# A decoder layer's expert dispatch by gathering instead of scattering rows, and query and key levels on ScalarE

## The diff under test

The 18 MB table of slots and its fill are gone. A table of 1 + T rows (row 0 is zero) takes the rows in their own order: `a3` stores each group of 512 rows as it is normalised, and `sl` stores the eight numbers beside each row. For the inverse list (row by slot) VectorE makes one-hot tiles in four sets (56 x 128 lanes, 56 x 72 tiles, and the row number's two parts times the latter) and TensorE sums 56 products of 128 x 144. In `mo` GpSimd gathers each block's rows, three indirect DMAs a block, by that list. In `qd` ScalarE makes the levels from PSUM, and VectorE casts them, after the dots of its step instead of before.

```diff
-        xs_d = scratch("rows_by_slot", (SLOTS, ROW))
+        TILES = -(-CAP // P)
+        h1_d = scratch("zero_row_then_h1_rows", (1 + T, ROW))
...
-                    sp.dma_start(xs_d.rearrange("(p a) d -> p a d", p=P), zeros[:, :].unsqueeze(1).broadcast_to([P, SLOTS // P, ROW])).then_inc(zeroed, 16)
+                    sp.dma_start(h1_d[0:1, :], zeros[0:1, :]).then_inc(zeroed, 16)
...
-                        if p + 1 < NPAIR:
+                        if p + 1 < NPAIR and products_first:
                             products_of((p + 1) * UN + i)
                         for b in range(i * NB // UN, (i + 1) * NB // UN):
                             dots_of(p, b)
+                        if p + 1 < NPAIR and not products_first:
+                            products_of((p + 1) * UN + i)
...
-                        dve.wait_ge(mm_done, m + 1)
-                        if m >= 2:
-                            dve.wait_ge(moved, m - 1)
-                        V.tensor_scalar(lv[:, m % 2, 0:hi - lo, :], psum[:, 2 * (m % 2):2 * (m % 2) + hi - lo, :], col("off_qkv"), col("c_qkv"),
-                                        ALU.add, ALU.mult).then_inc(lv_ready, 1)
+                        dve.wait_ge(lv_ready, m + 1)
+                        V.tensor_copy(qk[:, oc, lo * D:hi * D], lv[:, m % 2, 0:hi - lo, :].rearrange("p a n -> p (a n)")).then_inc(moved, 1)
...
-                        act.wait_ge(lv_ready, m + 1)
-                        S.copy(qk[:, oc, lo * D:hi * D], lv[:, m % 2, 0:hi - lo, :].rearrange("p a n -> p (a n)")).then_inc(moved, 1)
+                        act.wait_ge(mm_done, m + 1)
+                        if m >= 2:
+                            act.wait_ge(moved, m - 1)
+                        S.activation(lv[:, m % 2, 0:hi - lo, :], psum[:, 2 * (m % 2):2 * (m % 2) + hi - lo, :], ACT.Identity,
+                                     bias=col("low_qkv"), scale=col("c_qkv")).then_inc(lv_ready, 1)
...
+                    def store_h1(g):
+                        sp.wait_ge(hn_ready, g + 1)
+                        sp.dma_start(h1_table[:, g * LG:(g + 1) * LG, 0:D], h1[:, g * LG:(g + 1) * LG, :]).then_inc(h1_out, 16)
...
+                    sp.wait_ge(written, 1)
+                    sp.dma_start(h1_table[:, :, D:ROW], about).then_inc(about_out, 16)
+                    sp.wait_ge(about_out, 16)
...
-                    pool.wait_ge(written, 1)
-                    for g in range(TT):
-                        for k in range(2):
-                            pool.indirect_dma_start(out=xs_d[:, :], out_offset=bass.IndirectOffsetOnAxis(ap=slot_w[:, g, k:k + 1], axis=0),
-                                                    in_=h1_row[:, g, :], in_offset=None, bounds_check=SLOTS - 1,
-                                                    oob_is_err=False).then_inc(tp, 16)
-                    pool.wait_ge(tp, 16 * TT * 2)
...
+                    for c in range(SETS3):
+                        pe.wait_ge(hot, c + 1)
+                        for i in range(c * PER_SET, (c + 1) * PER_SET):
+                            last = PE.matmul(psum[:, 1, 0:2 * E * TILES], lane_hot[:, i, :], row_hot[:, i, :, :].rearrange("p a n -> p (a n)"),
+                                             start=(i == 0), stop=(i == NP3 - 1))
...
+                    for c in range(SETS3):
+                        these = slice(c * PER_SET, (c + 1) * PER_SET)
+                        V.tensor_tensor(lane_hot[:, these, :], lane_b[:, these].unsqueeze(2).broadcast_to([P, PER_SET, P]),
+                                        lanes_b[:, :].unsqueeze(1).broadcast_to([P, PER_SET, P]), ALU.is_equal)
+                        ch.link(V.tensor_tensor(tile_hot[:, these, :], tile_b[:, these].unsqueeze(2).broadcast_to([P, PER_SET, E * TILES]),
+                                                tiles_b[:, :].unsqueeze(1).broadcast_to([P, PER_SET, E * TILES]), ALU.is_equal))
+                        for part_no in range(2):
+                            done = V.tensor_tensor(row_hot[:, these, part_no, :], tile_hot[:, these, :],
+                                                   parts_of[:, part_no, these].unsqueeze(2).broadcast_to([P, PER_SET, E * TILES]), ALU.mult)
+                        done.then_inc(hot, 1)
...
+                    dve.wait_ge(table_done, 1)
+                    ch.link(V.tensor_copy(low_row[:, :], psum[:, 1, E * TILES:2 * E * TILES]))
+                    V.tensor_tensor(row_of_slot[:, :], psum[:, 1, 0:E * TILES], low_row[:, :], ALU.add)
...
-                    whole, rest = rows_of(xs_d, e, q)
-                    sp.dma_start(xg[:, u, 0:BT - 1, :], whole).then_inc(g_in[u], 16)
-                    sp.dma_start(xg[0:tile_rows(q, BT - 1), u, BT - 1, :], rest).then_inc(g_in[u], 16)
...
+                def tokens(b):
+
+                    pool.wait_ge(t_mm, b * BT + BT)
+                    pool.wait_ge(about_read, b * BT + BT)
+                    for t in range(BT):
+                        n, tile = tile_rows(b % BLOCKS, t), b // BLOCKS * TILES + b % BLOCKS * BT + t
+                        pool.indirect_dma_start(out=xg[0:n, b % 2, t, :], out_offset=None, in_=h1_d[:, :],
+                                                in_offset=bass.IndirectOffsetOnAxis(ap=row_of_slot[0:n, tile:tile + 1], axis=0),
+                                                bounds_check=T, oob_is_err=False).then_inc(g_in[b % 2], 16)
+                tokens(0)
                 for b in range(NBK):
                     q, u = b % BLOCKS, b % 2
+                    if b + 1 < NBK:
+                        tokens(b + 1)
```

More of the change, by code:

```diff
@@ L154, in decoder_kernel @@
         CAP = math.ceil(T * 2 / E * 1.25)
-        SLOTS = E * CAP
-        xs_d = scratch("rows_by_slot", (SLOTS, ROW))
+        TILES = -(-CAP // P)
+        h1_d = scratch("zero_row_then_h1_rows", (1 + T, ROW))
         base_d = scratch("x_plus_h1_rows", (T + BT * P, D))
@@ L219, in _ @@
                     ch.link(V.tensor_scalar(col("off_" + name), t8[:, 0:1], -0.5, 0.5, ALU.mult, ALU.add))
+                    ch.link(V.tensor_scalar(col("low_" + name), col("c_" + name), 0.5, -0.5, ALU.mult, ALU.add))
                 @block.gpsimd
@@ L579, in piece, with in_order @@
                 return p + (NPAIR if i >= len(PIECES) else 0), PIECES[i % len(PIECES)]
-            def in_order(products_of, dots_of):
+            def in_order(products_of, dots_of, products_first):
                 for m in range(UN):
@@ L617, in dots_of @@
                         last.then_inc(d_mm, 1)
-                    in_order(products_of, dots_of)
+                    in_order(products_of, dots_of, True)
                 @block.vector
@@ L637, in _ @@
                     dve.wait_ge(cleared, 1)
-                    in_order(products_of, dots_of)
+                    in_order(products_of, dots_of, False)
                 @block.scalar
@@ L1710, in decoder_kernel @@
         arg = sb("top_experts", [P, TT, 2], F32, L3)
-        slot_w = sb("slots_to_write", [P, TT, 2], I32, L3)
+        row_of_slot = sb("row_of_slot_by_tile", [P, E * TILES], I32, L3)
         expert_no = sb("expert_number", [P, 1], F32, L3)
@@ L1723, in decoder_kernel @@
         h1, about = h1_row[:, :, 0:D], h1_row[:, :, D:ROW]
+        h1_table = h1_d[1:1 + T, :].rearrange("(p g) d -> p g d", p=P)
         earlier_p = sb("ones_where_row_before", [P, P], F32, L3a)
@@ L1776, in decoder_kernel @@
             with phase("a3", "w", "pr", "wb", "w2", "io", "pp", "wm", "wv", *[f"x{i}" for i in range(RING)], "ln", "xm", "xv", "qm", "qv", "km", "kv", "vm", "vv",
-                       "sm", "sr", "ex", "et", "am", "av", "om", "or", "bd", "hn", "rm", "rv", "lm", "lv", "var", "std", "o", "ch", "cs") as (block, (
+                       "sm", "sr", "ex", "et", "am", "av", "om", "or", "bd", "hn", "rm", "rv", "lm", "lv", "var", "std", "o", "ho", "ch", "cs") as (block, (
                     w_in, p_in, wb_in, wb2_in, iota_done, prj_ready, w_mm, w_moved, xi0, xi1, xi2, xi3, ln_ready, xt_mm, xt_moved, q_mm, q_moved, k_mm, k_moved, v_mm, v_moved,
                     s_mm, s_ready, exp_done, et_ready, av_mm, ao_moved, o_mm, o_read, base_done, hn_ready, r_mm, r_moved, l_mm, l_moved,
-                    var_done, std_done, rows_out, chs, steps)):
+                    var_done, std_done, rows_out, h1_out, chs, steps)):
                 x_in = (xi0, xi1, xi2, xi3)
@@ L1814, in _ @@
                     sp.dma_start(router[:, :, :], a["L0_ffn_router_weight"].rearrange("(k p) e -> p k e", p=P)).then_inc(wb2_in, 16)
+                    def store_h1(g):
+                        sp.wait_ge(hn_ready, g + 1)
+                        sp.dma_start(h1_table[:, g * LG:(g + 1) * LG, 0:D], h1[:, g * LG:(g + 1) * LG, :]).then_inc(h1_out, 16)
                     for g in range(NG3):
+                        if g >= 1:
+                            store_h1(g - 1)
                         sp.wait_ge(base_done, g * LG + LG)
@@ L1820, in _ @@
```

(73 more changed lines are left out.)

## The computation

```python
# self-attention, levels of q, k, v and the scale of the dots
qkv = fq_floor(fq_floor(h) @ fq_round(w_qkv))       # floor(x / s), s a power of two from max|x|
dots = fq_floor(einsum('bhnd,bhmd->bhnm', q, k) * temp)   # needs max|dots| before the levels
...
# experts: each row goes to its two best experts, at most cap = 1120 rows for one expert
top_p, top_i = top_k(softmax(x @ router_weight), 2); top_p = top_p / sum(top_p)
order = argsort(exp_idx, stable=True); within = arange(N * K) - offsets[sorted_exp]
dst = where(within < cap, sorted_exp * cap + within, E * cap)
xt = zeros((E * cap, 512)).at[dst].set(x[order // K], mode='drop').reshape(E, cap, 512)
fc2 = einsum('ecf,efh->ech', gelu(einsum('ech,ehf->ecf', xt, moe_w1)), moe_w2)
out = h1 + zeros(N, 512).at[padded_tid].add(fc2 * padded_probs)
```

## The kernel as it stood

| | us |
|---|---|
| median of 3 runs (range) | 4235.66 (4234.53 to 4238.19) |
| the profiled execution's own time | 4238.76 |
| its span | 4236.8 |
| mean granted TensorE clock | 0.877 |
| PE, DVE, ACT, POOL busy | 3414.0, 2515.7, 1629.3, 873.8 |
| `qd`: first to last instruction | 290 to 511 |
| the 56 scatters: first to last issue | 3260.2 to 3330.9 |
| first load of token rows, first weight load for `mo` | 3339.1, 3340.2 |
| in `mo`, 3460 to 4110 (650 us): PE busy, DVE busy, ACT busy | 650.00, 242.94, 233.44 |
| fill of the slot table with zeros, issued at 128.2: to landing | 52.0 |
| scatter of 128 rows: issue to landing, median | 2.7 |

### One profiled run, no edit

How to read it: one execution, slowest core, us unless ns; L and a number is a source line. 1 busy time by engine, 2 the same in 40 slices (tenths; PEclk the granted TensorE clock), 3 DMA queues, 4 the chain that set the end, 5 groups by cost and what they waited for, 6 DMA issues and landing times. The chain is left out here.

```text
span 4236.8 us, 76941 instructions
## 1 busy us (share of the span) xinstructions
PE 3414.0 (81%) x30914; PEld 2544.5 (60%) x30914; DVE 2515.7 (59%) x3831; ACT 1629.3 (38%) x3064; POOL 873.8 (21%) x710
## 2 busy tenths in 40 slices
PE   0787753269656999999999999959993399999994
PEld 0343331146325788888888888735552299999993
DVE  8669879979873555555555555537764133333333
ACT  2222269968122343343444344322221233333333
POOL 0000012200000443343443344320112311111110
PEclk9999775555687999999999999969996699999997
DMA  4500033333032000110100110031101433333325
GB/s 154 184 1 1 9 111 107 95 92 95 12 140 88 21 29 29 43 43 29 30 29 29 47 39 29 10 74 31 41 21 55 177 91 87 87 84 84 84 44 153
DMA packets 140175, 276.56 MB, mean 65 GB/s; under 512 B 43464, under 2 KB 43464, under 8 KB 135776
## 3 DMA queue, kind: packets, MB, share of 16 engines
q1 hardware_dynamic: 124208, 239.60, 18.0%
q0 software_dynamic: 14592, 30.44, 4.1%
q10 hardware_dynamic: 1072, 2.10, 0.2%
HBM read 158.02 MB, written 102.23 MB: 61 GB/s over the span
## 5 line engine op out<-in xcount | busy, mean ns | idle before, releaser
L1636 DVE TENSOR_REDUCE arena<-psum 112x4 f32<-112x1504 f32 x256 | 441.6, 1725 | 531.0 <-PE psum L1455 531.0
L1359 POOL TENSOR_TENSOR arena<-arena 125x896 f32<-125x896 f32 x128 | 269.8, 2108 | 830.6 <-ACT arena L1599 637.5
L1599 ACT ACTIVATE arena<-psum 125x1792 f32<-125x1792 f32 x192 | 320.3, 1668 | 160.7 <-PE psum L1469 160.7
L1367 POOL TENSOR_TENSOR arena<-arena 125x896 f32<-125x896 f32 x128 | 269.7, 2107 | 221.2 <-ACT arena L1599 216.2
L2389 POOL DMA_INDIRECT x_plus_h_rows<-arena x72 | 114.6, 1592 | 731.1 <-DVE arena L2560 726.7
L2550 DVE TENSOR_TENSOR gelu_T_rest<-arena,gelu_T_high 128x384 fp32r<-128x384 f32 (+1 forms) x192 | 104.7, 547 | 269.0 <-ACT gelu_T_high L2496 269.0
L2411 PE MATMUL psum<-tokens_T_high,w_high 128*128 128x384 f32 (+1 forms) x768 | 255.4, 333 | 1.6 <-DVE tokens_T_rest L2525 1.6
L2413 PE MATMUL psum<-tokens_T_high,w_rest 128*128 128x384 f32 (+1 forms) x768 | 254.8, 332 | 0.0
L2412 PE MATMUL psum<-tokens_T_rest,w_high 128*128 128x384 f32 (+1 forms) x768 | 254.5, 331 | 0.0
L821 ACT ACTIVATE arena<-arena,scales 112x224 bf16<-112x224 uint8 x512 | 239.7, 470 | 2.1
L760 PE MATMUL psum<-arena 64*112 64x224 bf16 x512 | 79.2, 410 | 191.3 <-DVE arena L780 178.6
(11 more groups left out here) (361 smaller groups left out, 8813.2 us busy)
## 6 DMA issues: line engine op xcount, KB each, us to landing
arena<-L_ffn_moe_w SPq DMA_DIRECT2D x16, 2048.0 KB, 10.8
arena<-ctx SPq DMA_DIRECT2D x16, 1500.0 KB
rows_by_slot<-arena SPq DMA_DIRECT2D x1, 18200.0 KB, 52.0
arena<-x SPq DMA_DIRECT2D x14, 1024.0 KB, 13.2
arena<-arena SPq DMA_DIRECT2D x16, 896.0 KB, 7.0
arena<-x_after_attn SPq DMA_DIRECT2D x32, 448.0 KB, 16.3
dots_ints<-arena SPq DMA_DIRECT2D x16, 784.0 KB, 4.8
arena<-dots_ints SPq DMA_DIRECT2D x16, 784.0 KB, 5.5
```

Source lines behind the costliest of these rows:

```text
L1359: G.tensor_tensor(some_exps[:, r, :, :], prob[:, t, :, 0:NS], prob[:, t, :, NS:2 * NS], ALU.add).then_inc(paired, 1)
L1367: G.tensor_tensor(some_exps[:, 0, :, :], some_exps[:, 0, :, :], prob[:, 1, :, s * NS:(s + 1) * NS], ALU.add).then_inc(paired, 1)
L1599: S.activation(prob[:, t, :, :], score_psum(MC, 2 * NS), ACT.Exp, scale=SCALE2).then_inc(exp_done, 1)
L1636: return V.tensor_reduce(rmx[:, i // 2, i % 2, :], score_psum(HALF, HC), axis=AX.X, op=ALU.max).then_inc(r_free, 1)
```

## A guess before measuring

The prediction took VectorE as the limit in `qd`, TensorE after the change, and the scatters as holding 80 us after the slots. It summed 4235.7 - 26 - 45 = 4165 us, between 4142 and 4192.

## Measured

The edit saved 2.3% of the run time.

The changed kernel takes 4138.56 us (median, 4132.82 to 4141.95), beside 4236.92 us before: a ratio of 0.9767, 95% interval 0.975 to 0.9784. The profiled execution has a span of 4137.4 us, 99.4 less than before.

| stretch | before us | after us | change |
|---|---|---|---|
| start to the first VectorE operation of `qd` | 290.04 | 290.84 | +0.8 |
| `qd`, to VectorE's first operation behind it | 221.65 | 169.80 | -51.9 |
| from there to the start of `sl` | 2734.92 | 2735.93 | +1.0 |
| start of `sl` to the first expert product | 111.45 | 59.96 | -51.5 |
| first expert product to the end | 878.74 | 880.87 | +2.1 |

The account below looks back on a forecast made before the run.

Parts of the forecast that it names:

- the two places: `qd`, forecast to gain 26 us, and the stretch after the slots are known, where the scatters ran, forecast to gain 45.
- the dispatch: From slots to experts: scatters hold 80 us; one-hot elements about 20, short operations 3, store 10; about 35 come back, 45 gained.
- the forecast 26: Gain in `qd`: 0.55 us in each of 42 full steps, about as much in 14 half steps; 31 at best.
- TensorE as the new limit at 2.7 us a step: In `qd`, TensorE needs 1.90 us for the piece and twice 0.40 for dots; VectorE falls from 3.3 to 2.4 to 2.7.
- steps at the lower clock: In `qd`, some steps at the lower clock reduce the counted gain from 31 us at best to 26.
- The price of the cast: In `qd`, VectorE's cast of 1024 elements out of SBUF, estimated at 0.4 to 0.7 us.
- The clock: In `qd`, TensorE's granted clock of 0.89 should rise as its gaps close.
- Off the path: Zero fill, `a3` row stores and `mo` gathers were to add nothing; gathers have tens of microseconds a block.
- The slower ending: In `mo`, gathers queued on GpSimd with the adds arrive late: 4 us in each of 23 blocks, about 4257; slower 0.03.

## Afterwards

### Why the prediction was wrong

The kernel became 98.4 us faster (4236.92 to 4138.56 us, ratio 0.9767, 0.975 to 0.9784); I had forecast 71 us, 4165 us in a range from 4142 to 4192. The direction, the two places and the account of the dispatch were right. In the phase of query and key levels the gain, 51.9 us, was twice the forecast 26, because the forecast had the wrong limit for the step after the change and no term for a wait that disappears.

**The main cause.** About half of the gain is the phase of query and key levels, from 221.7 to 169.8 us. VectorE held it. (A step is one piece of products with the dots that go beside it; the piece has 1024 columns in a full step and 512 in a half step, and every fourth step is a half one.) A full step took VectorE 3.25 us, two maxima and the levels; with ScalarE making the levels it keeps two maxima and a short cast, 2.36 us on average. Over 42 full steps that is about 37 us. Another 13 us are a wait. Before, in 11 of the 14 groups of four steps, one step took 4.45 us:

```profile
397.71 3.17 PE L601 MATMUL psum<-arena 128*128 128x512 bf16 x8
397.73 2.09 DVE L634 TENSOR_REDUCE arena<-psum 112x1 f32<-112x896 f32 x2
...
400.81 0.59 PE L615 MATMUL psum<-arena 64*112 64x224 bf16 x8
400.92 1.34 DVE L627 TENSOR_SCALAR arena<-psum,scales 128x1024 int16<-128x1024 f32 x1 [1.10 <-PE psum L601]
...
402.18 2.08 DVE L634 TENSOR_REDUCE arena<-psum 112x1 f32<-112x896 f32 x2
...
405.43 2.08 DVE L634 TENSOR_REDUCE arena<-psum 112x1 f32<-112x896 f32 x2
```

TensorE made eight products in 3.17 us instead of 1.90, at a granted clock of 0.59 from 397.7 to 400.9, mostly the lower level of 1.2 GHz, and VectorE waited 1.10 us for them. In 1.90 us they would have ended at 399.6, before VectorE was free at 399.8. So the maxima here lie 4.45 us before the next (397.73 to 402.18), and those the usual 3.25 before the ones that follow (402.18 to 405.43). After the change eight products always take 1.90 us (310 to 440 us), and this wait is gone. The half steps gave under 2 us.

The gain needs both parts of the edit. With ScalarE making the levels but the cast still ahead of the maxima, the phase took 221.8 us, as before, and VectorE waited 41.4 of 132 us for levels; with the new order alone it took 224.5 us. The other half of the gain is the dispatch: the list of rows by slot from one-hot products in place of 56 scatters brought the first expert product 51.5 us nearer to the start of the slots' phase. With the gather alone the kernel took 4191.25 us, 48 us less than the 4239.0 of the kernel before, run beside it.

**The step that failed: TensorE as the new limit at 2.7 us a step.** I added its durations as they stood alone, 1.90 us for a piece of products and twice 0.40 for the dots, and got a gain of 0.55 us in each of 42 full and 14 half steps, 31 us, less 5 for steps at the lower clock. In the trace after, products of two full steps start 2.39 us apart with the eight dots between them: eight dots in a row take about 0.6 us, not 0.8, and the products start before the dots' recorded end. The trace of the kernel before showed it already: eight dots in a row 0.59 us (400.81), with the next products 0.53 us after their start. Of matmuls in a stream a duration holds a part that the next one overlaps. The Trainium skill says so in "TensorE: Matmul & The Clock Gate" (section "Step-by-step: what each phase is for"): the drain of one matmul overlaps the fill of the next. The trace agrees, with 0.40 us for four dots and 0.59 for eight.

Two runs show that VectorE sets the full step: with a quarter of the products left out it fell only from 2.36 to 2.33 us, and with a second cast in each piece it grew to 2.67 us and the phase by 14.0. The gain is thus 0.89 us in a full step rather than 0.55, but in a half step only about 0.1 (2.71 us before, 2.41 and 2.78 in turn after), where I had counted as much as in a full one. And I had counted the lower clock only as a loss after the change, 5 us; it had held VectorE before, and the 13 us of those waits, for which my sum had no term, went with it.

**The price of the cast.** I allowed 0.4 to 0.7 us for 1024 elements. The record shows 0.42, but the next operation starts 0.33 to 0.39 us after the cast's start. This too was on the cautious side, and it counts because VectorE, not TensorE, sets the step.

**The clock.** That the granted clock would rise as TensorE's gaps close was right: 0.89 before, 1.00 after in the same 30 us. With the levels on ScalarE but the cast ahead of the maxima, the clock and the waits both hold the phase. Four steps take about 13.6 us there and 9.7 with both parts of the edit; one piece of products in them takes 3.58 us instead of 1.90, and VectorE waits for its levels. So about 1.7 of these 3.9 us are the clock's and the rest the waits', by an estimate from these numbers; no run held the clock fixed.

**The dispatch.** I forecast 45 us, and 51.5 were measured. Of the 80 us that the scatters held I had allowed 35 for what replaces them, and 29.6 were used: from the start of the slots' phase to the first load for the experts are 41.9 us, of which 12.3 are the short operations that the kernel had before. The one-hot sets took 21.7 us, the small rows' store with the change of phase 4.9 where I had allowed 10 for the store alone.

**Off the path.** The zero fill's removal moved nothing: the levels' phase starts at 290.84 us instead of 290.04. The slower ending, gathers that come late in every expert block, did not happen: TensorE was busy 649.98 of 650 us there. The 2.1 us lost from the first expert product to the end, and 1.0 between the two places, are not explained.

**The range.** Its lower end, 4142 us, would have needed 94 us of gain; how it was worked out was not said. With the 31 us that I gave the levels' phase at best and the 51.5 measured in the dispatch the time would be 4153 us, inside the range, so it was the levels' phase that carried the time past the end.

### What to carry to other kernels

When engines take turns on a common list of pieces, moving work off the busiest can be only half of the edit: ask what its next operation now waits for, and place there something that was ready earlier. Here the move without the order gave nothing, and the order without the move gave nothing. To price a step on TensorE, take the distance between starts in a stretch where it runs without gaps, not the sum of separate durations; and to find which of two nearly full engines sets a step, take work from one and add work to the other. Look at all steps of a cycle before pricing one: here the half steps gave almost nothing, and one wait in four steps gave a quarter of the phase's gain.

### What the runs showed of the hardware

A cast from int16 to bf16 of 1024 elements in SBUF takes VectorE 0.33 us from start to start, while a comparison of 1792 bf16 elements with two broadcast operands takes 1.94 (3210.85 to 3212.79), 1.08 ns an element beside 0.32. The Trainium skill gives the conditions in "VectorE: DVE Perf Modes" (section "What auto-detection actually checks"): 16-bit tensors with a step of one for the packed mode; and for the fastest mode besides a single source that lies, like the destination, in SBUF, with outermost sizes even or equal. The cast, which meets these, ran at the faster rate; the comparison, which has two sources and in one of them repeats each element (a step of zero), did not. No run varied one condition alone.

Fifty-six scatters of 128 rows left GpSimd one every 1.28 us (0.98 busy and 0.30 until the next), 72 us in all, with nothing else at work. Seventy-two gathers of up to 128 rows, three for each block and spread over a stage that TensorE fills, cost it no wait beyond the first block.
